# The opening of a two-layer transformer kernel, reordered by batch

**Trace summary.** One profiled execution on the slowest core, in us unless ns is written; L12 is line 12 of the kernel. 1 busy time (PEld: TensorE's weight loads), 2 busy tenths in 40 slices (PEclk: granted clock), 3 DMA queues, 4 the chain that ended last, 5 costly groups with the idle time before them and its releaser, 6 DMA issues.

```text
span 1929.7 us, 67065 instructions
## 1 busy us (share of the span) xinstructions
PE 1637.2 (85%) x28905; PEld 908.7 (47%) x28905; DVE 1410.2 (73%) x3361; ACT 1199.9 (62%) x2142; POOL 254.4 (13%) x229
## 2 busy tenths in 40 slices
PE   2789999899857689898989888888889898988896
PEld 1123333233324355555556555555555555656554
DVE  7778888987668767676867768576767686776755
ACT  2047776677831466676766767666766676776652
POOL 1000000000010202020302112120302030301111
PEclk8569999999977799999999999999999999999998
DMA  6122102001023433325242432343333424243000
GB/s 150 25 51 80 39 3 51 2 3 27 1 57 78 120 89 74 87 66 133 54 119 53 126 73 82 67 118 68 74 98 81 108 54 119 54 133 66 6 8 17
DMA packets 152204, 130.83 MB, mean 68 GB/s; under 512 B 65013, under 2 KB 147381, under 8 KB 149893
## 3 DMA queue, kind: packets, MB, share of 16 engines
q1 hardware_dynamic: 134629, 125.75, 26.6%
q10 hardware_dynamic: 17280, 0.79, 0.6%
HBM read 79.25 MB, written 45.88 MB: 65 GB/s over the span
## 4 chain that ended last, share of the span: by engine, by line
PE 38%; DVE 11%; ACT 8%; issue 5%; DMA 4%; ACTq 1%; POOL 0%; POOLq 0%; DVEq 0%
PE pB L670 8%; PE pO L685 7%; PE pA L650 6%; PE pG L621 5%; PE pG L631 5%; DMA emr<-sce 4%; DVE mx L933 3%; ACT PB L795 3%; PE pG L566 2%; ACT VD L753 2%; ACT HT L708 1%; DVE bst L474 1%; PE pG L598 1%; PE pG L580 1%; PE pG L585 1%
## 5 line engine op out<-in xcount | busy, mean ns | idle before, releaser
L795 ACT ACTIVATE PB<-pB 128x512 f32<-128x512 f32 (+1 forms) x1496 | 838.2, 593 | 434.3 <-PE pB L670 413.3
L933 DVE TENSOR_REDUCE mx<-pA 128x1 f32<-128x512 f32 (+3 forms) x1000 | 635.6, 669 | 124.4 <-PE pA L650 123.0
L670 PE MATMUL pB<-QS,KS 85*32 85x256 bf16 (+3 forms) x11264 | 597.8, 283 | 65.3 <-ACT PB L795 45.0
L650 PE MATMUL pA<-KS,QS 82*32 82x256 bf16 (+2 forms) x8384 | 541.1, 311 | 70.6 <-DVE mx L933 40.1
L685 PE MATMUL pO<-PB,VD 128*32 128x128 f32 (+3 forms) x5632 | 456.7, 397 | 6.2 <-issue 4.3
L670 PEld LDWEIGHTS pB<-QS,KS 85*32 85x32 bf16 x11264 | 260.2, 97 | 341.3 <-ACT PB L795 239.1
L650 PEld LDWEIGHTS pA<-KS,QS 82*32 82x32 bf16 x8384 | 202.4, 97 | 295.4 <-DVE mx L933 119.6
L933 DVE TENSOR_REDUCE mxb<-pA 128x1 f32<-128x512 f32 x304 | 206.8, 680 | 9.4 <-PE pA L650 9.2
L497 POOL TENSOR_TENSOR rstd<-vareps,mhalf 128x4 f32<-128x4 f32 x68 | 69.1, 1016 | 1071.9 <-DVE vareps L483 1071.0
L685 PEld LDWEIGHTS pO<-PB,VD 128*32 128x32 f32 x5632 | 159.8, 111 | 37.5 <-issue 9.2
L621 PE MATMUL pG<-HT,wL 128*128 128x512 f32 x192 | 94.5, 615 | 27.6 <-ACT HT L708 25.1
(11 more groups left out here) (186 smaller groups left out, 1536.2 us busy)
## 6 DMA issues: line engine op xcount, KB each, us to landing
scq<-PQ SPq DMA_DIRECT2D x84, 384.0 KB, 3.5
QS<-scq SPq DMA_DIRECT2D x56, 576.0 KB
KS<-sck SPq DMA_DIRECT2D x84, 384.0 KB
sck<-PK SPq DMA_DIRECT2D x28, 384.0 KB, 5.1
wL<-in_wL SPq DMA_DIRECT2D x6, 576.0 KB, 4.9
QS<-mt SPq DMA_DIRECT2D x168, 8.0 KB, 2.1
rE<-in_rE SPq DMA_DIRECT2D x7, 256.0 KB, 12.0
emr<-sce SPq DMA_DIRECT2D x96, 4.0 KB, 1.8
```

The lines of the kernel that those rows point to most:

```text
L650: ins = pe.matmul(pA[QT * hd:QT * (hd + 1), a.a_bank(half, n), at:at + width], QS[0:R_A, r // NR, head, r % NR * QT:(r % NR + 1) * QT], ro ...
L670: ins = pe.matmul(pB[32 * i:32 * (i + 1), a.b_bank(h, v), at:at + width], KS[0:R_B, head, k0:k0 + 32], allowed(QS[0:R_B, x, head, :], 3, k ...
L795: act.activation(PB[:, pos_, 0:st.cols], pB[:, a.b_bank(h, v), 0:st.cols], ACT.Exp).then_inc(a.b_exped, 1)
L933: v.tensor_reduce(dst[:, gs[0]:gs[-1] + 1, tl[0]:tl[-1] + 1:step], pA[:, a.a_bank(half, n), 0:len(gs) * len(tl) * st.width] .rearrange("p ...
```

**Old kernel.**

| what | value |
|---|---|
| median of 3 executions | 1929.28 us (1927.95 to 1932.55) |
| the profiled execution's own time | 1931.52 us |
| its span | 1929.7 us |
| PE busy | 1637.2 us (85%) |
| VectorE (DVE) busy | 1410.2 us (73%) |
| ScalarE (ACT) busy | 1199.9 us (62%) |
| GpSimd (POOL) busy | 254.4 us (13%) |

**Computes.**

```python
x = x + _L0_attn_ref(_layernorm(x), w_qkv, w_proj, b_proj)      # dense softmax attention
x = x + _L0_ffn_ref(_layernorm(x), w_gate, w_up, w_down)        # x, h and all weights through fp4_quant_dequant
x = x + _L1_attn_ref(_layernorm(x), ...)                        # 6 layers, masked attention + GELU
x = x + _L1_ffn_ref(_layernorm(x), ...)                         # ReLU

def fp4_linear(x, w):
    xq = fp4_quant_dequant(x)
    wq = fp4_quant_dequant(w)
    return jnp.einsum('bsk,nk->bsn', xq, wq)
```

**Patch.** The input is loaded by batch: batch 0 first, batch 1 after the weights of the first stage. VectorE takes statistics and norms of batch 0's two chunks, statistics of the third chunk, and does the rest of batch 1 after the splits of batch 0. GpSimd clears VD, VU and ones instead of VectorE. TensorE's first transposes wait for the identity (ident_in) and the weights alone, and for the other constants only ahead of the scores. The load of batch 0's first q stack is issued between the two writes instead of behind both. The first score step waits for four of the five stack loads (64 counts); the second chunk's q stack is waited for only at the first step that reads it, 64 steps on. The transposes of the fp4 weights (pe_weights, act_weights) move from ahead of the score steps to slots 8 and 9 of the first half.

```diff
--- before.py
+++ after.py
@@ -229,7 +229,7 @@
         self.qk_filled, self.qk_evac = s("qk_filled"), s("qk_evac")
         self.qk_res, self.qk_mid, self.qk_split = s("qk_res"), s("qk_mid"), s("qk_split")
         self.q_written, self.k_written = ([s(f"{n}_written{x}") for x in range(CB)] for n in "qk")
-        self.stack = [s(f"stack{i}") for i in range(2)]
+        self.stack, self.stack_x1 = ([s(f"{n}{i}") for i in range(2)] for n in ("stack", "stack_x1"))
         self.v_filled, self.v_evac, self.v_placed = s("v_filled"), s("v_evac"), s("v_placed")
         self.a_scored, self.a_reduced = s("a_scored"), s("a_reduced")
         self.mx = s("mx")
@@ -343,13 +343,13 @@
...
-    "pe": [(513, "gx0"), (513, "gx1"), (515, "gg0"), (515, "gg1"), (516, "gg2"), (271, "ot2"), (275, "aht0"),
+    "pe": [(8, "gw0"), (513, "gx0"), (513, "gx1"), (515, "gg0"), (515, "gg1"), (516, "gg2"), (271, "ot2"), (275, "aht0"),
...
-    "act": [(512, "gx0"), (513, "gx1"), (515, "gs0"), (515, "gs1"), (269, "oev2"), (272, "on2"), (276, "aht0"),
+    "act": [(9, "gw0"), (512, "gx0"), (513, "gx1"), (515, "gs0"), (515, "gs1"), (269, "oev2"), (272, "on2"), (276, "aht0"),
...
@@ -439,7 +439,8 @@
         A0 = Attn(sem, "a0", False, B)
         A1 = Attn(sem, "a1", True, B * LAYERS)
 
-        x_in = sem("x_in")
+        x_in = [sem(f"x_in{b}") for b in range(B)]
+        ident_in, cleared = sem("ident_in"), sem("cleared")
         consts_in = sem("consts_in")
         made = sem("made")
         mask_in = sem("mask_in")
@@ -641,7 +642,9 @@
                     n = a.a_at[u]
                     st = a.a[n]
                     if n == a.a_first[st.k] and st.k % 2 == 0:
-                        half.wait(pe, a.stack[st.k // 2], 80, 80)
+                        half.wait(pe, a.stack[st.k // 2], 64, 64)
+                    elif n == a.a_first[st.k]:
+                        half.wait(pe, a.stack_x1[st.k // 2], 16, 16)
                     half.wait(pe, a.a_reduced, n + 1 - ABANKS, a.na)
                     for gg, r, (how, keys), at, width in st.parts:
                         for hd in range(NQ):
@@ -999,7 +1002,8 @@
             half.wait(sp, a.q_written[x], 48, 48)
             hs = slice(SH * s, SH * (s + 1))
             q = scq[half.b].rearrange("i j (d h) t -> (i j d) h t", h=H)
-            sp.dma_start(QS[0:R_PAIR, x, hs, :], q[:, hs, x * CH:(x + 1) * CH]).then_inc(a.stack[s], 16)
+            sp.dma_start(QS[0:R_PAIR, x, hs, :], q[:, hs, x * CH:(x + 1) * CH])\
+                .then_inc((a.stack, a.stack_x1)[x][s], 16)
 
         def load_k(sp, a, half, s):
             (half + -1).wait(sp, a.b_scored, a.b_end[2 * s + 1] + 1, a.nb)
@@ -1055,11 +1059,14 @@
                 move_max(sp, a, half, 1)
             if nxt:
                 write_parts(sp, a, half + 1, 0)
+                if not cur:
+                    load_q(sp, a, half + 1, 0, 0)
             if between is not None:
                 between()
             if nxt:
                 write_parts(sp, a, half + 1, 1)
-                load_q(sp, a, half + 1, 0, 0)
+                if cur:
+                    load_q(sp, a, half + 1, 0, 0)
             if cur:
                 move_max(sp, a, half, 2)
             if nxt:
@@ -1247,7 +1254,9 @@
         def pe_fp4(pe, b, name):
             kind, n = name[:2], int(name[2:])
             c = CB * b + n
-            if kind == "gx":
+            if kind == "gw":
+                pe_weights(pe)
+            elif kind == "gx":
                 pe.wait_ge(quant, quantised(b, x=n))
                 if b == 0:
                     pe.wait_ge(A0.a_reduced, B * A0.na)
@@ -1294,7 +1303,9 @@
         def act_fp4(act, b, name):
             kind, n = name[:2], int(name[2:])
             c = CB * b + n
-            if kind == "gx":
+            if kind == "gw":
+                act_weights(act)
+            elif kind == "gx":
                 act.wait_ge(f0_ht_filled, c + 1)
                 act.activation(HT[:, c * CH:(c + 1) * CH], gate_up[b][0][n], ACT.Identity).then_inc(f0_ht_ready, 1)
             elif kind == "gs":
@@ -1387,25 +1398,28 @@
 
         @block.sync
         def _(sp):
-            sp.dma_start(X[:, :, :], io["x"].rearrange("(t p) d -> p t d", p=P)).then_inc(x_in, 16)
-
-            for dst, src in ((ident[:, :], io["ident"]), (negm[:, :], io["negm"]),
-                             (floors[:, :, :, :], io["floors"])):
-                sp.dma_start(dst, src).then_inc(consts_in, 16)
-
+            def load_x(b):
+                sp.dma_start(X[:, b * NB:(b + 1) * NB, :], io["x"][b * S:(b + 1) * S, :].rearrange("(t p) d -> p t d", p=P))\
+                    .then_inc(x_in[b], 16)
+
+            load_x(0)
+            sp.dma_start(ident[:, :], io["ident"]).then_inc(ident_in, 16)
             sp.dma_start(wE[:, :, :], io["w0"][:, 0:3 * D].rearrange("p (a d) -> p a d", a=3)).then_inc(c0_in, 16)
             sp.dma_start(wL[:, 0:D], io["w0"][:, 3 * D:4 * D]).then_inc(c0_in, 16)
             sp.dma_start(rE[:, 0, :], io["b0"].partition_broadcast(P)).then_inc(c0_in, 16)
 
+            load_x(1)
+
             def all_stacks(ap, rows):
                 return ap, rows.unsqueeze(1).to_broadcast([ap.shape[0], H, ap.shape[2]])
-
 
             sp.dma_start(*all_stacks(KS[R_PAIR:R_B, :, :], io["kbits"])).then_inc(consts_in, 16)
             for x in range(CB):
                 sp.dma_start(*all_stacks(QS[R_PAIR:R_A, x, :, :], io["qzero"][:, x * CH:(x + 1) * CH]))\
                     .then_inc(consts_in, 16)
 
+            for dst, src in ((negm[:, :], io["negm"]), (floors[:, :, :, :], io["floors"])):
+                sp.dma_start(dst, src).then_inc(consts_in, 16)
             sp.wait_ge(zeroed, 2)
             for c, name in enumerate(("w_gate", "w_up")):
                 sp.dma_start(wn[:, 3 * c * P:(3 * c + 2) * P].rearrange("p (k d) -> p k d", k=2),
@@ -1470,10 +1484,10 @@
 
         @block.tensor
         def _(pe):
-            pe.wait_ge(consts_in, 16 * 6)
+            pe.wait_ge(ident_in, 16)
             pe.wait_ge(c0_in, 48)
             pe_half(pe, A0, Half(-1), A0.period, lnA.ready)
-            pe_weights(pe)
+            pe.wait_ge(consts_in, 16 * 5)
             for k in range(B):
                 pe_half(pe, A0, Half(k), A0.period, lnA.ready)
             pe_half(pe, A0, Half(B), A0.end, lnA.ready)
@@ -1486,7 +1500,6 @@
         @block.scalar
         def _(act):
             act_half(act, A0, Half(-1), A0.period)
-            act_weights(act)
             for k in range(B):
                 act_half(act, A0, Half(k), A0.period)
             act_half(act, A0, Half(B), A0.end)
@@ -1500,9 +1513,16 @@
                 return ap.unsqueeze(1).to_broadcast([P, n, D])
 
             g.wait_ge(made, 1)
-            for c in range(NC):
+            g.memset(VD[:, :], 0.0).then_inc(cleared, 1)
+            for c in range(CB):
                 ln_pow(g, lnA, c)
-            g.wait_ge(x_in, 16)
+            for z in range(NB):
+                g.memset(VU[:, z, :, HD:VW], float(1 << ones_in(z))).then_inc(cleared, 1)
+            g.memset(ones[:, :], 1.0)
+            for c in range(CB, NC):
+                ln_pow(g, lnA, c)
+            for b in range(B):
+                g.wait_ge(x_in[b], 16)
             g.wait_ge(c0_in, 48)
             g.tensor_tensor(HB[:, :, :], X[:, :, :], rows(rE[:, 0, :]), ALU.add).then_inc(A0.hb_step, HBN * B)
             for ln, c in ((lnB, 0), (lnB, 1), (lnB, 2), (lnC, 0), (lnC, 1), (lnB, 3)):
@@ -1530,21 +1550,21 @@
             v.memset(wn[:, 2 * P:3 * P], 0.0).then_inc(zeroed, 1)
             v.memset(wn[:, 5 * P:6 * P], 0.0).then_inc(zeroed, 1)
 
-            v.wait_ge(x_in, 16)
-            for c in range(NC):
+            v.wait_ge(x_in[0], 16)
+            for c in range(CB):
                 ln_stats(v, lnA, X, c)
-                if c:
-                    ln_norm(v, lnA, X, N, c - 1)
-            ln_norm(v, lnA, X, N, NC - 1)
-            v.memset(VD[:, :], 0.0).then_inc(zeroed, 1)
-            v.wait_ge(zeroed, 3)
-            for z in range(NB):
-                v.memset(VU[:, z, :, HD:VW], float(1 << ones_in(z)))
+            for c in range(CB):
+                ln_norm(v, lnA, X, N, c)
+            v.wait_ge(x_in[1], 16)
+            ln_stats(v, lnA, X, CB)
+            v.wait_ge(cleared, 1 + NB)
             v.memset(VDv[0:KT, :, :, :, HD:VW], 1.0)
             v.memset(VDv[KT:P, :, :, :, PW - 1:PW], 1.0)
-            v.memset(ones[:, :], 1.0)
-
             dve_half(v, A0, Half(-1), A0.period)
+            ln_norm(v, lnA, X, N, CB)
+            for c in range(CB + 1, NC):
+                ln_stats(v, lnA, X, c)
+                ln_norm(v, lnA, X, N, c)
             v.wait_ge(w0_in, 96)
             scr = [FFw[:, W0 * (i + 1):W0 * (i + 2)] for i in range(2)] + \
                 [FFw[:, 3 * W0 + W0 // QB * i:3 * W0 + W0 // QB * (i + 1)] for i in range(2)]
```

**Predicted.** Until 56.84 us a serial chain (load, norm, project, split, write, reload) was taken to bound the kernel, then the pace of the maxima. Gains 9 + 2.6 + 1 - 1 = 11.6 us gave 1917.7 us, between 1912 and 1924.

**After the run.** Change in run time: -0.34%.

The changed kernel takes 1923.81 us, the kernel before 1929.89 us (medians of 20 executions each); the ratio is 0.9966, with a 95% interval of 0.995 to 0.9982, or 6.6 us less (3.5 to 9.6); the two medians themselves lie 6.1 us apart. One of the changed kernel's 20 executions took 2327.71 us at a granted clock of 0.639, a slow state that no profile here shows, and the ratio leaves it out. The profiled execution of the changed kernel took 1923.19 us, with a span of 1921.4 us against 1929.7.

The account below looks back on a forecast made before the run.

Parts of the forecast that it names:

- The start of the chain: Opening: TensorE's first transposes, at 20.25 us behind a constant load, would start at about 11 us; 9 us gained (6 to 11).
- The clears: Opening: VectorE's clears held the first split until 27.91 us although q was ready at 25.31; 2.6 us gained.
- The stacks: Stack loads before the scores: last q stack leaves the wait, some 4 us, second write queues, some 3 back; 1 us gained.
- The weight transposes: First maxima: the weight transposes move there from idle time, costing about 1 us.
- The rounding of the weights: Opening: VectorE's rounding, now behind batch 1's norms, should just fit into the shorter load time.
- The slower end that was feared: Low clock lasting longer into stages TensorE bounds: 20 us at half speed would leave about 1940 us; chance of slower 0.03.

Follow-up runs that it names:

- the changed kernel again: No edit: the changed kernel run a second time, compared with the kernel before; 1928.95 us (median of 12) against 1934.07 (17), ratio 0.9957.

**Why the prediction was right in direction and too high in size.**

The forecast was 1917.7 us, a gain of 11.6, from four terms; measured are 1923.81 us and a gain of 6.6 (3.5 to 9.6).

**Main cause.** The kernel is faster because VectorE reaches the splits of batch 0's q and k 11.45 us earlier (27.91 to 16.46 us): half of the input comes first, batch 1's norms stand behind the splits and not ahead of them, the clears are GpSimd's, and TensorE, which no longer waits for all constants, has q ready at 14.02 us instead of 25.31. With the norms of batch 1 put back ahead of the splits, and all else as changed, the first split came at 28.72 and the first score step at 57.07 instead of 44.34 (56.84 before): without that order the opening gains nothing. Some 2.2 us of that loss come from the input's second half, which landed later in that execution. With the clears alone back on VectorE the first score step came at 49.05, 4.7 us later. How much the load by batch gives by itself, and what the new order would give under TensorE's old wait, no run tested.

**The start of the chain, forecast at 9 us: near in size, but it named one holder of two.** The trace of the kernel before put TensorE's start at 20.25 us down to a constant load, and the forecast took the earlier start for a gain of 9 us. The start moved by 11.33: GpSimd's clear of VD, which the forecast thought might hold it up, was over at 4.89 us, and GpSimd then waited for VectorE's variances until 6.45. But with that wait alone removed from the kernel before, TensorE started at 11.46 us, VectorE went on with norms and clears until 27.81, the first score step came at 56.61 and one execution took 1935.37 us beside a median of 1934.07. Two engines held the opening at once, and the row named only what TensorE was waiting for. The start became a gain because the same change also freed VectorE.

**The clears, forecast at 2.6 us: mis-sized.** In their own run they are worth 5.1 us at the first split. As a term to be added to the first they brought nearly nothing: from the first transposes to the first split the kernel before took 7.66 us, the changed one 7.54. q was ready at 14.02 us, but VectorE had waited for the second half of the input until 13.91, and took the third chunk's statistics ahead of the split at 16.46. The forecast overlooked that new wait. That 9 + 2.6 us came so near to the 11.45 us between the first splits is in part luck: the start brought more than forecast and the clears, as an added term, almost nothing.

**The stacks, forecast at 1 us: right as a sum, both parts too large.** The forecast was 4 us for leaving the fifth load out of the wait, less 3 for the q load that holds up the second write. From the first split to the first score step it was 28.93 us and is 27.88, 1.05 less. With the q load put back behind both writes, and all else as changed, it was 26.21 (16.27 to 42.48). There the k loads are issued 14.78 us after the first split, as before (14.76), and the step follows their issue after 11.43 us instead of 14.17: leaving the fifth load out is worth 2.7 us. The q load's move then costs 1.7: the k loads are issued 18.13 us after the first split, 3.4 later, and the step follows after 9.75, 1.7 sooner. The two errors of 1.3 us cancel, which is luck; that part of the change costs time. The sum of 1 us itself varies with the landing of the writes: in four profiles with the q load moved and the transposes behind the first scores the stretch took 27.5 to 29.8 us, and the longest of them, the changed kernel again, exceeds the 28.93 of the kernel before.

**The weight transposes, forecast at -1 us: near.** The stretch from the first score step to its maxima's rows grew from 55.2 to 57.1 us. With the transposes ahead of the scores it took 55.9, at the same granted clock of 0.53, so 1.2 us are theirs; since the scores then start 0.9 us later, the move costs 0.3 us at those rows.

**The rounding of the weights, forecast to just fit: right.** It ends at 43.03 us, 1.3 ahead of the first score step, though one chunk's norms ahead of it took 5.27 us instead of 1.11. They ran beside GpSimd's 4.49 us sum into HB. The Trainium skill, page "SBUF — State Buffer", section "Who interferes with whom", says that VectorE in a two-port mode, which a tensor_scalar like these norms can enter, contends with GpSimd for a shared pair of ports: the first to issue holds it for its whole instruction, and the other stops instead of slowing down. This trace agrees in size: 1.11 us alone, 5.27 beside the 4.49 us sum.

**The slower end that was feared, a low clock for longer, did not come in the profiles.** The first maxima ran at a granted clock of 0.53, before at 0.54, and the stretch from 650 us to the end at 0.98, before at 0.97.

**From the opening to the end: the step that failed in size.** The terms made 11.6 us; in the first profile of the changed kernel 10.6 were there at the first maxima's rows and 10.5 at 650 us, in a second one 7.4 and 10.4. The mark at 650 us (the load of the second masked layer's late weights: 649.62 and 649.75 against 660.12) scatters itself, since the stretch from the first maxima's rows to it took 545.0 to 548.4 us in eight profiles. At the end of the first profile 8.3 were left, and the ratios of the times say 6.6 in one comparison and 8.3 (2.5 to 14.1) in the other. The forecast took the rest of the kernel as fixed. It is not: from that mark to the end the eight took 1269.6 us (before), 1273.1 (before, with TensorE's wait alone removed), 1271.8 and 1280.3 (changed kernel), 1277.1 (changed, with the clears back on VectorE), 1280.6 (with the transposes back ahead), 1276.9 (with the q load back behind both writes) and 1284.5 (with batch 1's norms back ahead). The last of these had the late mark of the kernel before and the longest rest, so a long rest is not tied to an early mark. Of the 2.2 us between the first profile of each kernel, 1.4 are the granted clock in the last chunk: TensorE's four transposes took 0.66 us before, at 1.00 (2.4 GHz) and after 2.94 us of idle time, and in the changed kernel 1.12, at 0.50 (1.2 GHz) and after 5.53 us; the eight matmuls behind them took 5.65 at 0.71 and 6.58 at 0.56. Over the whole stretch the clock was 0.97 or 0.98 in all eight, and what else makes the scatter is not shown. Whether the changed program is also longer there by some microseconds on average is open: the first interval (3.5 to 9.6) leaves out 10.5, the second holds it, and two profiles with the old opening are too few to tell.

**What to carry to other kernels.**

The engine that a row names as releaser ended one wait; before its time is entered as a gain, look at what the next engine down the chain was doing until its own start, and count only the later of the two. Order the opening by what the first dependent step needs, and keep work on data that arrives later behind it, on every engine's queue; here one load in the wrong place cost 1.9 us at the first score step, and one chunk's statistics an estimated 2.4 (from q at 14.02 to the split at 16.46 us), which no run tested. In a kernel of 1.9 ms whose remainder varies by 15 us between profiles, read a gain of ten from marks close to the change, and expect the median to show it only roughly.

**What was not expected of the hardware.**

The landing of a transfer in the crowded opening varies: of six profiles with the load by batch, VectorE took up the second half of the input at 13.72 to 14.92 us in five and at 16.13 in one, and the same three writes released the load behind them 5.0 us after their issue in one execution of the changed kernel and 7.2 us in another. In that second execution the first split was 1.0 us later too, and the first score step moved from 44.34 to 47.23 us, by a quarter of the opening's gain.
